# A four-layer audio tower: the quantised feed-forward works on pairs of groups with four groups in flight, and the last chunk is routed in two pieces

**Profile.** The page is one execution under the profiler, slowest core; times in us unless marked ns, Lnnn a source line. Parts: engine busy times, 40 slices in busy tenths (PEclk is TensorE's granted clock), DMA queues, the critical chain, the costliest instruction groups (busy, mean ns, idle before and its releaser), DMA issues. The chain is left out here.

```text
span 1191.2 us, 22447 instructions
## 1 busy us (share of the span) xinstructions
PE 1071.0 (90%) x9410; PEld 868.4 (73%) x9410; DVE 814.1 (68%) x1570; ACT 472.9 (40%) x750; POOL 198.6 (17%) x171
## 2 busy tenths in 40 slices
PE   6799989989899999999999998789979889559997
PEld 4688866767555669788796977667747667459997
DVE  6877768868667755338465569989867777447674
ACT  3565553565322224123040241111137655236664
POOL 1101112300511100000000022344430102311111
PEclk9899999989999999999999999999988898679999
DMA  8860004000000000000000001000030000429992
GB/s 291 253 203 2 2 19 201 1 1 1 1 1 1 1 1 1 2 1 2 1 2 1 1 2 45 1 1 1 1 142 2 1 2 14 152 81 343 347 347 108
DMA packets 29077, 76.81 MB, mean 64 GB/s; under 512 B 5411, under 2 KB 22116, under 8 KB 23346
## 3 DMA queue, kind: packets, MB, share of 16 engines
q1 hardware_dynamic: 26274, 72.32, 16.8%
q0 software_dynamic: 2704, 3.06, 0.8%
HBM read 57.93 MB, written 18.40 MB: 64 GB/s over the span
## 5 line engine op out<-in xcount | busy, mean ns | idle before, releaser
L747 POOL TENSOR_TENSOR var_eps<-moments,c_eps 92x4 f32<-92x4 f32 x31 | 8.0, 257 | 618.7 <-DVE mean L1895 618.6
L1373 PE MATMUL ps<-work,w2a 128*128 128x368 f32 x256 | 80.3, 473 | 3.6 <-issue 3.6
L1373 PEld LDWEIGHTS ps<-work,w2a 128*128 128x128 f32 x256 | 48.3, 190 | 33.6 <-issue 4.2
L1904 DVE TENSOR_TENSOR h<-h,ps 92x1024 f32<-92x1024 f32 x20 | 24.3, 1215 | 52.5 <-PE ps L1385 24.2
L1562 ACT ACTIVATE work<-work 92x736 f32<-92x736 f32 x64 | 52.4, 819 | 18.6 <-DVE work L2056 18.4
L1002 PE MATMUL ps<-ident,work 92*92 92x92 f32 x512 | 52.5, 259 | 7.6 <-ACT work L1562 5.6
L1591 ACT COPY work<-ps 92x736 f32<-92x736 f32 x64 | 46.8, 770 | 31.2 <-PE ps L1002 30.8
L1413 PE MATMUL ps<-wf,work 128*92 128x256 f32 x192 | 48.3, 394 | 10.9 <-DVE h L2458 10.1
L1002 PEld LDWEIGHTS ps<-ident,work 92*92 92x92 f32 x512 | 45.7, 133 | 16.5 <-issue 7.7
L1214 PE MATMUL ps<-xT,wf 128*128 128x368 f32 x144 | 51.0, 496 | 0.0
L1413 PEld LDWEIGHTS ps<-wf,work 128*92 128x92 f32 x192 | 29.3, 163 | 26.7 <-issue 17.9
(11 more groups left out here) (344 smaller groups left out, 2776.2 us busy)
## 6 DMA issues: line engine op xcount, KB each, us to landing
w2a<-in_W SPq DMA_DIRECT2D x18, 1024.0 KB, 7.5
sorted_x<-zrow SPq DMA_DIRECT2D x108, 130.0 KB, 3.0
w<-in_W SPq DMA_DIRECT2D x10, 1024.0 KB, 6.1
wf<-in_W SPq DMA_DIRECT2D x10, 1024.0 KB, 8.0
w2a<-in_w2a SPq DMA_DIRECT2D x1, 4096.0 KB, 12.1
w2a<-in_w SPq DMA_DIRECT2D x2, 1280.0 KB, 5.3
work<-sorted_x SPq DMA_DIRECT2D x19, 130.0 KB, 4.9
wf<-in_wf SPq DMA_DIRECT2D x1, 2316.5 KB
```

The lines of the kernel that those rows point to most:

```text
L1373: last = pe.matmul(pb[:, m, 0:CH], wt[:, j, m * P:(m + 1) * P], a2_uv[:, b, j, :], start=(b == 0 and j == 0), stop=(b == 1 and j == 7))
```

**Starting point.**

- measured time, median of 3 runs: 1191.15 us (1188.41 to 1192.0)
- profiled execution, its own time: 1192.98 us
- span in the profile: 1191.2 us
- TensorE (PE) busy: 1071.0 us, 90%
- TensorE weight loads (PEld) busy: 868.4 us, 73%
- VectorE (DVE) busy: 814.1 us, 68%
- ScalarE (ACT) busy: 472.9 us, 40%
- GpSimd (POOL) busy: 198.6 us, 17%
- mean granted TensorE clock: 0.959

**Reference program.**

```python
# feed-forward of layer 2: I = 704 hidden, D = 256
def fp4_quant_dequant(x):                    # blocks of 16 along the last dim
    scale = maximum(max(abs(xb), -1) / 6.0, 1e-12)
    xn = xb / scale
    return GRID[searchsorted(MID, abs(xn))] * sign(xn) * scale
gate = fp4_linear(x, w_gate)                 # 704 <- 256
y = fp4_linear(x, w_up)
h = silu(gate) * y
out = fp4_linear(h, w_down)                  # 256 <- 704
...
# attention of layer 3, then its routed feed-forward
y = softmax(causal(q @ k.T / 16)) @ v
h = h + (y @ W_proj.T + b_proj)
x = layernorm(h)
route = sigmoid(x @ Wr + br)                 # 8 experts
max_ind = argmax(route); max_prob = max(route)
out = gelu(x @ W1[max_ind]) @ W2[max_ind] * max_prob
```

**Change tried.** In ffn2 gate and up are made four groups ahead. Silu is written straight into one of four buffers of the hidden rows and multiplied in place. Blocks are scaled and the rounding constant is added for two groups in one instruction, save for the first two and the last two groups. Those instructions are split in two halves (ratios, sums) that stand in different turns. The input rows of the last chunk are quantised two groups at a time, one turn earlier. In attn3 the last chunk is two pieces of two groups, from the projection to the scatter, and the routing of the chunks before it is moved by a step in places. PIECES lists all routed parts.

```diff
-X_QUANTISED = 5
+X_QUANTISED = 4
+F2_AHEAD = 4
+
+F2_JOBS = [(0, 1), (1, 1)] + [(k, 2) for k in range(2, NGROUP - 2, 2)] + [(NGROUP - 2, 1), (NGROUP - 1, 1)]
 
 STAGES = ["init", "tok", "attn0", "mix", "ffn0", "attn1", "ffn1", "wquant", "attn2", "ffn2", "attn3",
           "expert"]
...
+
+
+    def __init__(self, n, chunk, g0, groups):
+        self.n, self.chunk, self.groups = n, chunk, groups
+        self.here = slice(g0, g0 + groups)
+        self.all = slice(G * chunk + g0, G * chunk + g0 + groups)
+        self.cols = slice(g0 * T, (g0 + groups) * T)
+
+
+LAST = NCHUNK - 1
+PIECES = [Piece(c, c, 0, G) for c in range(LAST)] + [Piece(LAST, LAST, 0, 2), Piece(LAST + 1, LAST, 2, 2)]
+
+
 def routed_at(k):
 
 
     def chunk_from(first):
         c, g = divmod(k - first, G)
...
-
-    return tuple(chunk_from(2 * G + n) for n in range(5))
+        return PIECES[c] if g == 0 and 0 <= c < LAST else None
+
+    return tuple(chunk_from(2 * G + n) for n in (0, 1, 2, 3, 4, 5))
 
 
 def unit_lists():
...
+                if k == NGROUP + 2:
+                    yield ("y", LAST)
         last = NCHUNK - 1
         if routed:
-            yield from (("oT", last), ("y", last), ("pre", last - 1), ("rT", last), ("l", last), ("pre", last))
+            yield from (("oT", last + 1), ("y", last + 1), ("pre", last - 1), ("rT", last), ("l", last),
+                        ("rT", last + 1), ("l", last + 1), ("pre", last), ("pre", last + 1))
         else:
...
 
     def ffn2():
 
-        ahead = [("gate", 0, 1), ("up", 0, 1)]
-        yield from ahead
-        for k in range(UNROLL * G):
+        for k in range(1, F2_AHEAD):
+            yield from (("gate", *divmod(k, G)), ("up", *divmod(k, G)))
+        for k in range(NGROUP):
             u, g = divmod(k, G)
             yield ("hT", u, g)
-            if k + 2 < UNROLL * G:
-                yield ("gate", (k + 2) // G, (k + 2) % G)
-                yield ("up", (k + 2) // G, (k + 2) % G)
+            if k + F2_AHEAD < NGROUP:
+                yield from ((n, *divmod(k + F2_AHEAD, G)) for n in ("gate", "up"))
             if k == X_QUANTISED:
                 yield ("qT",)
...
-        f2_hT = view(act, 12864, I2B, T)
+        f2_h = view(act, 10752, F2_AHEAD, I2, parts=T)
+        f2_hT = view(act, 13568, I2B, T)
 
         q_scratch_w = [view(act, 4424, 1536), view(act, 5960, 1536)] + [view(act, 9032 + 96 * n, 96) for n in range(3)]
         q_scratch_x = [view(w0, 0, 1024), view(w0, 1024, 1024)] + [view(w0o, 96 * n, 96) for n in range(3)]
 
         f2_last_xn, f2_last_ex, f2_last_x = (view(act, 1024 * n, G, D, parts=T) for n in range(3))
-        f2_last_s = [view(act, 3072 + 16 * n, D // QB, parts=T) for n in range(G + 2)]
-        q_scratch_h = [[view(w0, I2 * n, I2), view(w0, I2 * (2 + n), I2), view(w0o, 0, 96), view(w0o, 288 + 96 * n, 96),
-                        view(w0o, 192, 96)] for n in range(2)]
+        f2_last_s = [view(act, 3072 + 32 * n, 2 * D // QB, parts=T) for n in range(4)]
+        q_scratch_h = [[view(t, at, 2 * I2), view(t, at + 2 * I2, 2 * I2), view(w0o, 0, 96),
+                        view(w0o, 192 + 96 * n, 96), view(w0o, 96, 96)] for n, (t, at) in enumerate(((w0, 0), (act, 3200)))]
 
         staged = [view(w1, G * ROW * n, G, ROW, parts=T) for n in range(2)]
         o = 2 * G * ROW
...
-            def hidden_rows(k):
-                xn, ex, _, scales, _ = (t[0:T] for t in q_scratch_h[k % 2])
-                rows_of(h_rounded, k, xn, ex, scales[:, 0:I2 // QB], f2_h[:, k % 2, :]).then_inc(h_quant, 1)
-
...
+            def hidden_rows(j):
+                first, n = F2_JOBS[j]
+                xn, ex, _, scales, _ = (t[0:T] for t in q_scratch_h[j % 2])
+                nb = I2 // QB
+                for i in range(n):
+                    at = slice(i * I2, (i + 1) * I2)
+                    rows_of(h_rounded, j, xn[:, at], ex[:, at], scales[:, i * nb:(i + 1) * nb],
+                            f2_h[:, (first + i) % F2_AHEAD, :]).then_inc(h_quant, 1)
+
+            def last_rows(half):
+                xn, ex, to = (t[:, 2 * half:2 * half + 2, :].rearrange("p g d -> p (g d)")
+                              for t in (f2_last_xn, f2_last_ex, f2_last_x))
+                rows_of(x_rounded, half, xn, ex, f2_last_s[2 + half], to).then_inc(x_quant, 1)
+
+            def send_rows(p):
+                if p.n == 0:
                     pool.wait_ge(loaded["zero"][0], loaded["zero"][1])
-                pool.wait_ge(rows_staged, c + 1)
-                pool.wait_ge(placed, c + 1)
-                for g in range(G):
+                pool.wait_ge(rows_staged, p.n + 1)
+                pool.wait_ge(placed, p.n + 1)
+                for g in range(p.here.start, p.here.stop):
+                    n = G * p.chunk + g
                     pool.indirect_dma_start(
-                        out=sorted_x, out_offset=bass.IndirectOffsetOnAxis(
-                            ap=place_of[:, G * c + g:G * c + g + 1], axis=0),
-                        in_=staged[c % 2][:, g, :], in_offset=None).then_inc(rows_sent[c % 2], 16)
+                        out=sorted_x, out_offset=bass.IndirectOffsetOnAxis(ap=place_of[:, n:n + 1], axis=0),
+                        in_=staged[p.chunk % 2][:, g, :], in_offset=None).then_inc(rows_sent[p.chunk % 2], 16)
+
...
@@ -815,13 +847,18 @@
                         continue
                     if stage == "ffn2":
 
-                        for k in range(UNROLL * G):
-                            if k > 0:
-                                hidden_rows(k)
-                            if 1 <= k <= G:
-                                last_rows(k - 1)
-                            if k > G and k % G == 1:
-                                root(k // G - 1)
+                        hidden_rows(1)
+                        for half in range(2):
+                            hidden_rows(2 + half)
+                            last_rows(half)
+                        hidden_rows(4)
+                        root(0)
+                        hidden_rows(5)
+                        hidden_rows(6)
+                        root(1)
+                        for j in range(7, len(F2_JOBS)):
+                            hidden_rows(j)
+                        root(2)
                         root(UNROLL - 1)
                         continue
                     if stage == "tok":
...
-                        root(1)
-                        send_rows(0)
-                        root(2)
-                        send_rows(1)
-                        root(3)
-                        send_rows(2)
-                        send_rows(3)
+                        for p in PIECES:
+                            root_of(p)
+                            if p.chunk == 1:
+                                send_rows(PIECES[0])
+                            if p.chunk == 2:
+                                send_rows(PIECES[1])
+                        for p in PIECES[2:]:
+                            send_rows(p)
                         continue
                     for u in range(UNROLL):
                         if stage in out_bias:
...
+                def piece_projected(p):
+                    slots.emptied(pe, ("oT", p.n))
+                    pb = slots.take(pe, ("y", p.n))
+                    for g in range(p.here.start, p.here.stop):
+                        for kb in range(KB):
+                            last = pe.matmul(flat(pb, G * D)[0:T, g * D:(g + 1) * D], oT[:, kb, g * T:(g + 1) * T],
+                                             w_o[:, kb, :], start=(kb == 0), stop=(kb == KB - 1))
+                    done(last, ("y", p.n))
 
                 def projected(u):
                     slots.emptied(pe, ("oT", u))
...
                             expert_ranks(picked)
-                last = NCHUNK - 1
+                        if k == NGROUP + 1:
+                            piece_T(PIECES[LAST])
+                        if k == NGROUP + 2:
+                            piece_projected(PIECES[LAST])
                 if layer == 3:
-                    outputs_T(last)
-                    projected(last)
-                    expert_ranks(last - 1)
-                    rows_T(last)
-                    route_logits(last)
-                    expert_ranks(last)
+                    late, first, second = PIECES[LAST - 1:]
+                    piece_T(second)
+                    piece_projected(second)
+                    expert_ranks(late)
+                    rows_T(first)
+                    route_logits(first)
+                    rows_T(second)
+                    route_logits(second)
+                    expert_ranks(first)
+                    expert_ranks(second)
                 else:
...
@@ -1389,21 +1454,22 @@
                         slots.emptied(pe, ("xT", u))
 
             for _ in loop(pe, "ffn2"):
-                gate_up(0, 1)
+                for k in range(1, F2_AHEAD):
+                    gate_up(*divmod(k, G))
                 for k in range(UNROLL * G):
```

(243 more changed lines are left out.)

157 lines of the change are left out of this document (68 added, 89 removed).

**Outcome.** The kernel now needs 0.84% less time.

The kernel after took 1182.49 us (median of 4 runs, 1181.9 to 1183.27), the kernel before 1191.58 us beside it: a ratio of 0.9916, interval 0.9903 to 0.993. It is 9.1 us faster; 16 us had been forecast.

A forecast was written before the change was run, and what follows sets the result against it. The prediction took TensorE and VectorE as nearly level in the quantised feed-forward, VectorE with GpSimd setting the early pace, and the routing's end as a serial chain: 1191 - 12 - 4 = 1175 us, range 1163 to 1188.

The forecast's parts named there:

- half of TensorE's 23.6 us of waits in the feed-forward go, 12 us: Quantised feed-forward: waits for quantised hidden rows (13.5 us) and the residual sum (10.1 us) were to halve, saving 12 us.
- only small instructions gain: Quantised feed-forward, VectorE: pairing saves only the fixed part of small instructions, 4 to 5 us; long ones cost as before.
- VectorE would no longer have to stop at each hand-over: Quantised feed-forward: VectorE no longer stops at each group's hand-over; part of the 12 us, no size of its own.
- The rival: Feed-forward: pairs reach GpSimd later, TensorE waits 0.8 us more at each of six pairs, 1196 us; slower by over 0.3%: 0.06.
- the routing's end gives 4 us: End of the last routing, a serial chain on the path: projection and scatter savings less repeated chains, net 4 us.
- Half of the last projection ahead: Routing's end: half of the last projection, 6.51 us in one block, now runs ahead, saving 3.2 us.
- Two scatters less behind the last places: Routing's end: two of four scatters before the gather can run under the second piece's routing, saving about 3 us.
- The charge of 2 us for the short chains run twice: Routing's end: VectorE runs the short expert and place chains twice, costing about 2 us.

**Why the prediction was right or wrong.**

The total came out inside the range (1182.49 us, forecast 1175, range 1163 to 1188) and faster, as forecast. That was partly luck, as its two terms came out the wrong way round: the feed-forward gave next to nothing where 12 us had been put down, and attention with routing gave about 10 us where 4 had been. The two errors had opposite signs.

**The main cause.** With the attention and the routing changed alone the kernel took 1183.64 us, ratio 0.9921 to the kernel before; the whole change has 0.9916. With the feed-forward changed alone the ratio was 0.9981. So nearly all of the gain comes from the last attention and its routing, where the last chunk is now routed in two pieces and the chunks before it a turn later. The pieces give 5.4 us in the traces.

**The step "half of TensorE's 23.6 us of waits in the feed-forward go, 12 us" failed.** The stage took 147.01 us before and 146.92 us after. Two steps of the reasoning held: TensorE's 13.5 us of waits on GpSimd are gone, in the whole change and with the feed-forward changed alone, and VectorE was busy 7.2 us less in the stage (123.91 us before, 116.72 us after; 4 to 5 had been estimated, on the ground that only small instructions gain, but the long ones gained too, 156 ns a pair). The step that VectorE would no longer have to stop at each hand-over did not hold: its waits for TensorE's gate and up products rose from 3.1 us in four to 14.1 us in nine. What was missed is that VectorE runs its instructions in order and that each down product takes the PSUM block of the product before it, which is free only when VectorE has added that product to h. The order of the change puts this sum behind a long pass (turns count the groups from 0): in turn 0 and turn 2 behind the quantisation of two groups of input rows, in turn 10 behind the whole quantisation of a group. TensorE then stood for 7.17, 6.08 and 6.36 us, and the down products behind these waits took 5.22, 5.63 and 5.63 us instead of 2.92 us, 7.7 us more in all. After the first two of them VectorE in its turn waited 3.34 and 4.05 us for them. The first case, where the product before had ended at 750.22 us and TensorE then waited from 754.72 us:

```profile
752.90 2.12 DVE L2496 TENSOR_SCALAR work<-h,mean,rstd 92x256 f32<-92x256 f32 x2
...
760.73 0.69 DVE L2433 TENSOR_TENSOR work<-work 92x512 f32<-92x512 f32 x1
761.33 0.41 DVE L2588 TENSOR_TENSOR h<-h,ps 92x256 f32<-92x256 f32 x1
```

In sum TensorE's idle time in the stage fell only from 24.8 to 22.8 us, and its busy time rose by 2.0 us at the lower mean clock (0.95 before, 0.93 after), so the stage kept its length.

With just these three sums moved ahead of the long passes the stage took 135.40 us in the profiled execution, 11.5 us less, of which 8.6 us are idle time of TensorE and 2.9 us busy time. VectorE was busy there for 115.32 us, nearly as long as with the sums behind. So it was the order that held TensorE, and not the amount of VectorE's work. The size is less sure: the median was 1175.89 us, ratio 0.9859, some 7 us below the whole change, as the profiled execution was the fastest of its four. The median alone would not tie the gain to the sums either, since the version with only the routed rows normalised a turn later also came to 1177 us, for a reason that stays open; the stage's length and the waits in the trace do, by one profile. So by these measures the order cost between 7 and 11.5 us of the 12 us forecast.

**The rival had the right mechanism in part.** It said that pairs hand over later and make TensorE wait. TensorE did wait longer in fewer places, but for the sum on VectorE, and never for GpSimd's quantised rows, and that consumed the gain without turning it into a loss.

**The step "the routing's end gives 4 us" was mis-sized.** From the last scores to the gather the trace has 53.06 us before and 47.29 us after, 5.8 us; with the last chunk in one piece again it has 52.71 us and the kernel takes 1186.73 us, so 5.4 us of it are the pieces. By the ratios of all executions the pieces are worth less, 3.8 us. The three terms of the 4 us can be read apart. Half of the last projection ahead had been put at 3.2 us: the last projection ended 27.1 us after the last scores before (at 1025.1 us) and 24.4 us after (at 1018.7 us), 2.6 us less, though other work and the clock lie in that stretch too. Two scatters less behind the last places had been put at 3 us: from the first scatter behind the last places to the gather it was 8.4 us before (1042.69 to 1051.10 us) and 5.5 us after (1036.07 to 1041.53 us), 2.9 us less. The charge of 2 us for the short chains run twice is the term that failed: from the end of the projection to that scatter it was 17.6 us before and 17.4 us after, so the second pass cost nothing net. It isn't free in itself, as TensorE waited 2.86 us for the second piece's experts, which VectorE chooses only after the first piece's places; beside it the instructions, transposes and logits of each piece are shorter, and what pays for it was not measured apart.

**A term was missing.** The attention itself, up to its last scores, went from 122.32 to 117.88 us. Before, TensorE waited there for the normalised rows of the chunks to be routed, 4.5 us in two waits; after, with TensorE's transposes of them a turn later, that wait does not appear. It doesn't come back when VectorE's normalisation is put in the same turn as the transposes. With one piece and the later turns the attention still took 117.82 us, so the pieces are not its cause. How much of the 4.4 us is the wait and how much the clock isn't settled: with the feed-forward changed alone, where the waits of 4.5 us are all there, this stretch took 119.84 us, 2.5 us less than before, and two profiles of one kernel differ by 4.1 us in it. What gave this part of the gain stays open. These rows are the waits of TensorE in the kernel before, 876 to 1001 us:

```profile
PE ps L866 <- DVE xhat L1869: 4.5, 2, 2.4
PE ps L1002 <- ACT work L1562: 2.9, 3, 1.8
```

The longest waits there of the kernel after are others, and none is for the normalised rows:

```profile
PE ps L1044 <- DVE work L2175: 4.8, 3, 3.0
PE ps L1044 <- ACT work L1629: 2.5, 3, 1.6
```

**What to carry to other kernels.**

When work is made ahead and joined into longer instructions, go through the in-order stream of the engine that does it and ask of each small instruction that frees a PSUM block what now stands ahead of it: a sum of 0.41 us behind an 8 us pass stopped TensorE for 7 us, and moving three such sums gave some 7 us over the change as it was. Count the waits that replace those removed, not only those removed. At the end of a serial stage, cut the last block in two so that the first half's hand-over runs under the second half's work: here it gave 5.4 us in the traces and 3.8 us by the ratios, though the small instructions ran twice.

**What the runs showed of the hardware.**

A long wait cost TensorE more than its length. The windows of the kernel after and, below, of the kernel with three residual sums of the feed-forward moved ahead of long VectorE passes (the first busy time is TensorE's, and the column behind the five busy times is the granted clock):

```profile
748.00:768.00 20.00, 12.83 (x61) 9.17 (x60) 19.42 (x24) 1.72 (x5) 9.06 (x6) 0.83 0.00 0
768.00:788.00 20.00, 13.92 (x73) 11.33 (x72) 16.21 (x21) 2.73 (x8) 9.07 (x6) 0.89 0.00 1
...
808.00:828.00 20.00, 20.00 (x116) 16.32 (x115) 15.17 (x19) 3.72 (x9) 6.12 (x4) 1.00 0.00 1
```

```profile
748.00:768.00 20.00, 15.21 (x80) 12.06 (x79) 19.42 (x24) 2.96 (x8) 8.49 (x6) 0.91 0.00 0
768.00:788.00 20.00, 17.50 (x96) 13.60 (x96) 18.88 (x24) 2.96 (x8) 8.54 (x6) 0.91 0.00 1
```

Twelve matmuls of the down product took 2.92 us when TensorE came to them busy and 5.22 to 5.63 us after waits of 6 to 7 us, close to twice as long; after a wait of 2.18 us they took 4.57 us, with other waits shortly before. A wait of that length alone did not do it: in the kernel before they took 2.96 us after one of 2.25 us. A product of the kernel after, and that of the kernel before:

```profile
771.41 2.92 PE L1479 MATMUL ps<-wf,work 128*92 128x256 f32 x12
```

```profile
826.95 2.96 PE L1413 MATMUL ps<-wf,work 128*92 128x256 f32 x12 [2.25 <-DVE h L2458]
```

The slow products ran in large part at the lower of the clock's two levels, 1.2 instead of 2.4 GHz. The Trainium skill, "TensorE: Matmul & The Clock Gate", section on the HAM clock gate, says that the array's clock is set to one of these two by how busy it has been lately; the trace agrees, with 0.83 granted in the window of the first long wait and 1.00 where TensorE never waited.

One instruction over two groups saved a fixed part, also on long instructions. These rows (behind the bar total busy us and mean ns of one) are of the kernel before and of the kernel after:

```profile
L2315 DVE TENSOR_TENSOR w<-w 92x704 f32<-92x704 f32 x16 | 14.2, 889 | 0.5
```

```profile
L2433 DVE TENSOR_TENSOR work<-work 92x1408 f32<-92x1408 f32 x3 | 4.9, 1622 | 0.1
```

Two of 889 ns became one of 1622 ns, 156 ns less a pair. The Trainium skill, "VectorE: DVE Perf Modes", section on the TRN2 errata, says that instructions that read SBUF pay a fixed cost each, so that one large tile pays it once; the rows agree, with 156 ns here.

The same program also varied between executions: the version with the routed rows normalised a turn later reached the third feed-forward at 730.36 us in one profile and at 724.72 us in another, and its nine executions took 1172.81 to 1187.76 us.
